# A fused transformer block on one core: the rescaling factors of online softmax by another route, part of the low halves on another engine, and loads reordered

## The chip, the cores and the metric

One Trainium2 chip, one core used. The metric is the device time of one execution of the program, in microseconds (us), as the median of three runs. Engines: PE is TensorE, DVE VectorE, ACT ScalarE, POOL GpSimd, SP SyncE (which here only issues DMAs). SBUF is the working memory (128 partitions), PSUM the accumulation memory (8 banks of 128 x 512 float32, named `s0 s1 t0 t1 k v o a` here).

## The reference, cut to what matters

Three layers are computed one after the other on a state `x` of 128 rows by 512 channels.

```python
# 1. cross-attention, 16 heads of 32 channels, 12,544 context rows
q = w8a8_linear(layernorm(x), wq, bq)      # rows of x and of wq quantised to +-127
k = cond @ wk.T + bk;  v = cond @ wv.T + bv  # in float32
o = softmax(q k^T / sqrt(32) + mask) v
x = x + w8a8_linear(o, wo, bo)
# 2. gated linear attention (8 heads), 3. mixture of 16 experts, top 2
x = x + gla(layernorm(x));  x = x + moe(layernorm(x))
```

The context is 25 MB, the experts' weights another 25 MB. Layer 1 takes most of the time.

## The kernel before

**Chunks and groups.** The context comes in 25 chunks (the first of 256 rows, the others of 512). Each chunk is copied by ACT into a high part `c_hi` (`split`, L749) and the remainder, `c_lo`, is made by POOL as `raw - c_hi` (L911). A projection is then three products of high and low parts, summed in PSUM (`project`, L456 for keys, L461 for values). A *group* is 12 matmuls that fill one bank: for a chunk `c`, groups 0 to 3 are the keys of four head groups, groups 4 to 7 the values of 128 rows each. The list `GROUPS` sets their order, and ACT copies each finished group into `k_ring` or `v_ring` (`evict`, L759 and L765), adding the key bias `bk_c`. PE alternates between banks `k` and `v` for groups.

**Blocks.** Chunks 0 and 1 are block 0, then three chunks make a block, and chunks 23 and 24 are block 8. For each of the 9 blocks, 16 units (4 head groups by 4 tiles of 32 rows of `x`) are worked through in 8 pairs. For pair `p`, PE does `score(2p)`, the first group due, `score(2p+1)`, `apply(p-2)` (the product of probabilities and values, L521, into bank `o`), and then the other groups due; `groups_at` sets how many groups stand ahead of a pair, so projections run ahead into the next block. `score` (L488) waits until the keys of its block and head group are evicted (`kept`), and, for each head, until DVE has finished with the bank (`masked`).

**DVE and ACT.** `mask_unit` (L989) adds the mask, keeps the running minimum of the negated scores and writes `prob`; `combine` (L1010 to L1016) makes the row maxima; ACT takes exponentials (`exponentials`, L784); DVE transposes them (`turn`, L1000) for `apply`.

**The head of a block.** Block `s` finds new maxima, so what was accumulated before has to be scaled. DVE takes the difference of maxima (`take_drop`, L1020), ACT its exponential (`make_factor`, L789), giving `factor`, 128 x 64: a column for each unit and head, and the same on each of the four sets of 32 partitions. The accumulator `acc` has the channels on its partitions, so PE turns the columns by 64 matmuls of 32 x 32 (`turn_columns`, L499), whose stationary operand is a column broadcast over 32 channels. This stands on PE right behind the block's first score. `rescale` (L1027) multiplies `acc` by bank `a` and the row sums by `factor`. `fold` (L1033, L1035) adds the new row sums and bank `o`.

**The end.** After the last unit, PE turns the last factor, applies the last two pairs and sums the row sums over partitions (L599). DVE inverts them (L1125), PE turns the 64 columns of `inv_l` as it turned the factor, and DVE multiplies `acc` by them (L1128). Then come the transposes of `acc` (L611), the bias `bv_b` (L1130), the quantisation and the output projection. `stay_warm` is a run of matmuls whose output nobody reads.

**The start.** SP issues all DMAs in order: `x`, the four pieces of `wk` with the first chunk behind the first piece, the identity, eight small ones for the biases `bq` and `bk` (L388), `wv`, `wq`, chunk 1, 16 pieces of mask, `wo`. POOL makes `wk_lo` of two pieces (DVE the other two), `c_lo` of chunk 0, `wv_lo` (L927), `c_lo` of chunk 1. DVE quantises `x` and `wq` (L961 to L972).

**Loads at the end.** The 16 experts (1.5 MB each) take 7 slots that lie on memory of layer 1. Experts 0 and 1 are loaded when all pairs of block 7 are applied, the weights of layer 2 when all groups are projected, experts 2 and 3 after the last score, 4 to 6 when everything is applied.

## Time and profile before

| | |
|---|---|
| three runs | 1004.17, 1005.69, 1005.93 us; median 1005.69 us |
| the profiled execution's own time | 1005.6 us |
| its span | 1003.9 us |
| PE busy | 947.2 us (94%), 15,619 matmuls |
| DVE busy | 753.9 us (75%) |
| ACT busy | 583.5 us (58%) |
| POOL busy | 199.6 us (20%) |
| mean granted clock of TensorE | 0.974 |

The profile covers one execution, and its times count from the start of the span. A matmul's end is modelled, so the distance between two starts tells more than a duration. A float32 matmul of 32 x 32 appears as two records. What stands in brackets behind an instruction is how long its engine was idle ahead of it and what ended that. "issue" there is time in which the engine waited for nothing that the profile shows.

### The profile page before, as it was taken

Reading aid. Unit: us, or ns where it says so; the run is one execution under the profiler, and the core shown is the slowest. Engines: PE = TensorE matmul, PEld = TensorE weight load, DVE = VectorE, ACT = ScalarE, POOL = GpSimd, SP = SyncE. Lnnn points to the kernel's source line nnn. Section 1 sums busy time; section 2 is a strip of 40 time slices with the busy share of each in tenths; the row PEclk is TensorE's granted clock in tenths of the full one; section 3 lists DMA queues with packets and bytes.
Section 4 is the critical chain, followed back from the end, with each engine's and each line's share of the span. In section 5 each row is a group of like instructions: output and inputs, shape, how many; then the busy total and the mean of one; then the engine's idle time right before and its main releaser. Section 6 shows DMA issues by size and latency. Waiting matters only on the chain.

```text
span 1003.9 us, 36328 instructions
## 1 busy us (share of the span) xinstructions
PE 947.2 (94%) x15619; PEld 681.7 (68%) x15619; DVE 753.9 (75%) x2013; ACT 583.5 (58%) x1556; POOL 199.6 (20%) x127
## 2 busy tenths in 40 slices
PE   4999999999999999999999999999999899588998
PEld 3777766777677776677676677777666575354886
DVE  5577657777777777767777777877789979756995
ACT  4265646664666466546656565556567655523874
POOL 5212202220222012201221121112111100001697
PEclk9999989999999999999999999999999989589999
DMA  8211211031112111211121111112111122950591
GB/s 214 91 45 44 33 46 44 4 74 44 45 44 34 45 44 46 32 44 44 46 32 44 44 52 27 44 45 57 21 44 45 23 77 86 306 190 1 170 357 49
DMA packets 85681, 69.73 MB, mean 69 GB/s; under 512 B 55424, under 2 KB 75792, under 8 KB 82064
## 3 DMA queue, kind: packets, MB, share of 16 engines
q1 hardware_dynamic: 85520, 67.42, 22.4%
...
## 4 chain that ended last, share of the span: by engine, by line
PE 77%; DVE 10%; POOL 4%; issue 4%; ACT 2%; SPq 1%; DMA 1%; POOLq 0%; DVEq 0%; ACTq 0%
PE bank_k L461 13%; PE bank_v L456 13%; PE bank_k L456 13%; PE bank_v L461 11%; PE bank_o L521 9%; PE bank_s L488 8%; POOL expert_lo L938 4%; DVE probT L1000 3%; DVE prob L989 3%; PE bank_s L710 2%; ACT prob L784 1%; PE bank_a L499 1%; PE bank_t L480 1%; PE bank_t L488 1%; DMA raw<-in_ctx_rest 1%
## 5 line engine op out<-in xcount | busy, mean ns | idle before, releaser
L784 ACT ACTIVATE prob<-prob,neg_max 128x384 f32<-128x384 f32 (+2 forms) x576 | 330.1, 576 | 253.4 <-DVE neg_max L1016 253.4
L989 DVE CUSTOM_DVE_ANT_0 prob<-bank_s,mask_sb,neg_max 128x384 f32<-128x384 f32 (+2 forms) x288 | 155.7, 578 | 174.8 <-PE bank_t L488 125.3
L911 POOL TENSOR_TENSOR c_lo<-raw,c_hi 128x512 fp32r<-128x512 f32 (+1 forms) x100 | 128.9, 1291 | 638.4 <-ACT c_hi L749 638.4
L1000 DVE STREAM_TRANSPOSE probT<-prob 128x1536 f32<-128x1536 f32 (+2 forms) x144 | 234.4, 1628 | 3.3 <-ACT prob L784 1.1
L989 DVE CUSTOM_DVE_ANT_0 prob<-bank_t,mask_sb,neg_max 128x384 f32<-128x384 f32 (+2 forms) x288 | 155.0, 575 | 0.0
L521 PEld LDWEIGHTS bank_o<-probT,v_ring 128*32 128x32 f32 x6272 | 95.3, 112 | 48.9 <-issue 41.0
L488 PE MATMUL bank_s<-k_ring,q_sb 32*32 32x384 f32 (+1 forms) x2048 | 112.4, 485 | 11.1 <-DVE nm_raw L989 5.6
L488 PE MATMUL bank_t<-k_ring,q_sb 32*32 32x384 f32 (+1 forms) x2048 | 115.6, 487 | 0.0
L521 PE MATMUL bank_o<-probT,v_ring 128*32 128x64 f32 x6272 | 107.5, 224 | 8.2 <-issue 5.9
L784 ACT ACTIVATION_READ_ACCUMULATOR prob<-prob,neg_max 128x1 f32 x576 | 109.0, 189 | 0.0
L456 PE MATMUL bank_k<-c_hi,wk_hi 128*128 128x512 f32 (+1 forms) x200 | 81.1, 405 | 14.9 <-POOL c_lo L911 14.9
L461 PE MATMUL bank_k<-wv_hi,c_hi 128*128 128x512 f32 x196 | 81.7, 417 | 1.8 <-issue 1.8
L456 PE MATMUL bank_v<-c_hi,wk_hi 128*128 128x512 f32 (+1 forms) x200 | 82.8, 414 | 0.1
L461 PE MATMUL bank_v<-wv_hi,c_hi 128*128 128x512 f32 x196 | 80.2, 409 | 0.2 <-ACT k_ring L759 0.2
L456 PE MATMUL bank_v<-c_lo,wk_hi 128*128 128x512 f32 (+1 forms) x200 | 79.3, 396 | 0.9 <-issue 0.9
L456 PE MATMUL bank_v<-c_hi,wk_lo 128*128 128x512 f32 (+1 forms) x200 | 78.7, 394 | 0.0
L456 PE MATMUL bank_k<-c_lo,wk_hi 128*128 128x512 f32 (+1 forms) x200 | 77.9, 390 | 0.0
L456 PE MATMUL bank_k<-c_hi,wk_lo 128*128 128x512 f32 (+1 forms) x200 | 77.7, 388 | 0.0
L461 PE MATMUL bank_k<-wv_lo,c_hi 128*128 128x512 f32 x196 | 77.3, 394 | 0.0
L461 PE MATMUL bank_k<-wv_hi,c_lo 128*128 128x512 f32 x196 | 76.9, 392 | 0.0
L461 PE MATMUL bank_v<-wv_lo,c_hi 128*128 128x512 f32 x196 | 76.7, 391 | 0.0
L461 PE MATMUL bank_v<-wv_hi,c_lo 128*128 128x512 f32 x196 | 76.5, 390 | 0.0
(233 smaller groups left out, 1456.5 us busy)
## 6 DMA issues: line engine op xcount, KB each, us to landing
...
```

The costliest lines, as they stand in the source:

```text
L456: mm = nc.tensor.matmul(to[:, 0:w], a[:, cc, k * P:(k + 1) * P], b[:, cc, 0:w], start=(m == 0), stop=(m == 11))
L461: mm = nc.tensor.matmul(to[:, :], keys, b[:, cc, :], start=(m == 0), stop=(m == 11))
L480: mm = nc.tensor.matmul(to[:, off:off + Q * n].rearrange("p (j a) -> p j a", j=n), q_sb[rows, g, Q * t:Q * (t + 1)], keys[:, :, Q * i:Q * ...
L488: mm = nc.tensor.matmul(to[:, 0:P * n].rearrange("p (n j a) -> p n j a", n=n, a=Q), q_sb[rows, g, Q * t:Q * (t + 1)], keys[:, :, :, Q * i: ...
L499: mm = nc.tensor.matmul(to[D * r:D * (r + 1), g * T + Q * t:g * T + Q * (t + 1)], src[0:Q, n:n + 1].to_broadcast([Q, D]), ident[0:Q, 0:Q], ...
L521: mm = nc.tensor.matmul(bank["o"][D * r:D * (r + 1), g * T + 2 * Q * half:g * T + 2 * Q * (half + 1)], v_ring[:, (first + j) % V_SLOTS, h ...
L710: mm = nc.tensor.matmul(ps_s[e % 2][:, :], a[:, c, :], b[:, :, c, :], start=(c == 0 and n == 0), stop=(c == CC - 1 and n == 2))
L784: nc.scalar.activation(held, held, ACT.Exp, bias=neg_max[s % 2][:, n:n + 1], scale=-1.0, accum_out=row_sum[s % 2][:, n:n + 1]).then_inc(pr ...
L911: nc.gpsimd.tensor_tensor(c_lo[c % 2][:, cc, 0:w], raw[c % 2][:, cc, 0:w], c_hi[c % 2][:, cc, 0:w].bitcast(F32), ALU.subtract)\
L938: nc.gpsimd.tensor_tensor(experts_lo[e % EXPERT_SLOTS][:, 2, :], experts_at[e % EXPERT_SLOTS][:, 2, :], down_hi[e % 3][:, :].bitcast(F32), ...
L989: nc.vector.tensor_tensor_reduce(out=prob[u % PROB_SLOTS][:, r, 0:w], in0=ps_head[r][:, 0:w], in1=mask_sb[:, t, 0:w], scale=-1.0, scalar=n ...
L1000: nc.vector.transpose(probT[p % 2][:, :, 0:tiles_of(s), Q * (u % 2):Q * (u % 2 + 1)], prob[u % PROB_SLOTS][:, :, 0:cols_of(s)] .rearrange( ...
```

## The change

1. **Turning the factor.** POOL writes `factor` out into a new buffer `spread` (four copies of 32 x 512, `spread_factor`), and PE turns that with four transposes of 128 x 128 in place of the 64 small matmuls. On PE the turn moves from behind the block's first score to behind `apply(p-2)`; on DVE `rescale` moves behind the second `mask_unit`. `spread` takes 2 KiB, for which the key ring loses one of its 13 pieces; the table `RING` is rewritten.
2. **Order at a block's head.** Key group 0 of a block's last chunk changes places with value group 7 of the chunk ahead, so it is no longer the last group projected before the block's first score. The `c_hi` parts of that chunk are made accordingly (`SPLITS`).
3. **The end.** `apply` of the second last pair goes ahead of the last turn. The inverse row sums are applied after the transposes of `acc`, where rows of `x` are on the partitions: four small reciprocals, one multiplication by a broadcast, and no turn of `inv_l`. The row sums are folded ahead of the addition of `bo_b`.
4. **Low parts.** For chunks 0 and 1 and for `wv`, POOL makes the first two of four low parts and DVE the last two.
5. **Bias loads** are issued by ACT's queue at its start.
6. **Expert loads.** All seven first experts are loaded when everything is applied.

```diff
-K_PIECES = 13
+K_PIECES = 12
...
-    GROUPS += [(_a, k) for k in range(8)] + [(_b, k) for k in (0, 1, 4, 5, 6, 7)] + [(_c, k) for k in (0, 1)]\
-        + [(_b, 2), (_b, 3)] + [(_c, k) for k in (4, 5, 6, 7, 2, 3)]
+    GROUPS += [(_a, k) for k in range(8)] + [(_b, k) for k in (0, 1, 4, 5, 6)] + [(_c, 0), (_b, 7)]\
+        + [(_c, 1), (_b, 2), (_b, 3)] + [(_c, k) for k in (4, 5, 6, 7, 2, 3)]
...
+SPLITS = {}
+for _c in range(2, NB):
+    for _k in range(CC):
+        _late = block_of(_c) < BLOCKS - 1 and _c == chunks_of(block_of(_c))[-1]
+        SPLITS.setdefault(first_group(_c) - (4, 3, 2, 2)[_k] if _late else first_group(_c) - 5 + _k, []).append((_c, _k))
...
@@ sync
-            for dst, src in ((bq_c, bq), (bk_c, bk)):
-                for r in range(HG):
-                    sp.dma_start(dst[D * r:D * (r + 1), :], src.rearrange("(d r) g -> r d g", r=HG)[r])\
-                      .then_inc(bias_landed, 16)
...
-            sp.wait_ge(applied, PAIRS * (BLOCKS - 1))
-            for e in range(2):
-                load_expert(e)
             sp.wait_ge(projected, ALL_GROUPS)
...
-            sp.wait_ge(scored, HEADS * ALL_UNITS)
-            for e in range(2, 4):
-                load_expert(e)
             sp.wait_ge(applied, ALL_PAIRS)
-            for e in range(4, EXPERT_SLOTS):
+            for e in range(EXPERT_SLOTS):
                 load_expert(e)
@@ tensor
             def turn_factor(s):
-                pe.wait_ge(factor_ready, s + 1)
+
+                pe.wait_ge(factor_spread, NT * (s + 1))
                 if s >= 1:
                     pe.wait_ge(scaled, 2 * s)
-                turn_columns(factor, bank["a"]).then_inc(factor_turned, 1)
+                for g in range(G):
+                    tr = nc.tensor.transpose(bank["a"][:, g * T:(g + 1) * T],
+                                             spread[:, g, :, :].rearrange("p r d -> p (r d)"), ident[:, :])
+                tr.then_inc(factor_turned, 1)
...
                 score(2 * p)
-                if p % PAIRS == 0 and p > 0:
-                    turn_factor(p // PAIRS - 1)
...
                 if p >= 2:
                     apply(p - 2)
+                if p % PAIRS == 0 and p > 0:
+                    turn_factor(p // PAIRS - 1)
...
+            apply(ALL_PAIRS - 2)
             turn_factor(BLOCKS - 1)
-            for p in range(ALL_PAIRS - 2, ALL_PAIRS):
-                apply(p)
+            apply(ALL_PAIRS - 1)
...
-            pe.wait_ge(inv_ready, 1)
-            turn_columns(inv_l, bank["s1"]).then_inc(inv_turned, 1)
...
-            pe.wait_ge(o_ready, 1)
+            pe.wait_ge(folded, BLOCKS)
@@ scalar
+            for dst, src in ((bq_c, bq), (bk_c, bk)):
+                for r in range(HG):
+                    act.dma_start(dst[D * r:D * (r + 1), :], src.rearrange("(d r) g -> r d g", r=HG)[r])\
+                      .then_inc(bias_landed, 16)
             act.wait_ge(dve_chain, 3)
@@ gpsimd
-                for cc in range(CC):
+                for cc in range(CC if c > 1 else CC // 2):
...
-            for c in range(CC):
+            for c in range(CC // 2):
                 pool.wait_ge(w_hi_ready, CC + c + 1)
...
+            def spread_factor(s):
+
+                pool.wait_ge(factor_ready, s + 1)
+                for tile in range(NT):
+                    rows = slice(Q * tile, Q * (tile + 1))
+                    per_head = factor[rows, :].rearrange("p (g t r) -> p g t r", g=G, t=NT)[:, :, tile, :]
+                    nc.gpsimd.tensor_copy(spread[rows, :, :, :], per_head.unsqueeze(3).to_broadcast([Q, G, HEADS, D]))\
+                      .then_inc(factor_spread, 1)
+
             for c in range(1, NB):
+                if c > chunks_of(1)[-1] and c == chunks_of(block_of(c))[0]:
+                    spread_factor(block_of(c) - 2)
                 split(c)
+            for s in range(BLOCKS - 2, BLOCKS):
+                spread_factor(s)
@@ vector
+            def split_rest(c):
+
+                w = NI * width_of(c)
+                for cc in range(CC // 2, CC):
+                    dve.wait_ge(ctx_hi_ready, CC * c + cc + 1)
+                    nc.vector.tensor_tensor(c_lo[c % 2][:, cc, 0:w], raw[c % 2][:, cc, 0:w],
+                                            c_hi[c % 2][:, cc, 0:w].bitcast(F32), ALU.subtract)\
+                      .then_inc(ctx_lo_ready, 1)
+
+            split_rest(0)
             link(rounded(xq[:, :], x_norm[:, :]))
...
+            for c in range(CC // 2, CC):
+                dve.wait_ge(w_hi_ready, CC + c + 1)
+                nc.vector.tensor_tensor(wv_lo[:, c, :], wv_nat[:, c, :], wv_hi[:, c, :].bitcast(F32),
+                                        ALU.subtract).then_inc(w_lo_ready, 1)
...
+            split_rest(1)
+            rounded(wq_q[:, :, :], wq_nat[:, :, :]).then_inc(quant_ready, 1)
...
+                mask_unit(2 * p + 1)
                 if q == 0 and s >= 1:
                     rescale(s - 1)
-                mask_unit(2 * p + 1)
...
-            nc.vector.reciprocal(inv_l[:, :], bank["s0"][:, 0:COLUMNS]).then_inc(inv_ready, 1)
-            dve.wait_ge(inv_turned, 1)
-            dve.wait_ge(folded, BLOCKS)
-            nc.vector.tensor_tensor(flat, flat, bank["s1"][:, :], ALU.mult).then_inc(o_ready, 1)
+            for tile in range(NT):
+                rows = slice(Q * tile, Q * (tile + 1))
+                sums = bank["s0"][rows, 0:COLUMNS].rearrange("p (g t r) -> p g t r", g=G, t=NT)[:, :, tile, :]
+                ins = nc.vector.reciprocal(inv_l[rows, :].rearrange("p (g r) -> p g r", g=G), sums)
+            link(ins)
```

**PE at the head of block 2**, as the program has it. Before, from the block's first score (L488) to the next projection (L456); `bank_a` is where the factor is turned:

```order
L456 MATMUL bank_k<-c_hi_73,wk_lo 128x512
L488 MATMUL bank_s<-k_ring,q_sb 32x384 x8
L488 MATMUL bank_t<-k_ring,q_sb 32x384 x8
L499 MATMUL bank_a<-ident,factor 32x32 x64
L456 MATMUL bank_v<-c_hi_73,wk_hi 128x512
```

In the change, from the second score (now L487) of the same pair on:

```order
L455 MATMUL bank_v<-c_hi_73,wk_lo 128x512
L487 MATMUL bank_s<-k_ring,q_sb 32x384 x8
L487 MATMUL bank_t<-k_ring,q_sb 32x384 x8
L513 MATMUL bank_o<-probT_80,v_ring 32x64 x48
L498 MATMUL bank_a<-ident,spread 128x128 x4
L455 MATMUL bank_k<-c_hi_72,wk_hi 128x512
```

The turn has moved from behind the first score, past one group, the second score and one application, and is 4 matmuls in place of 64.

**DVE at the start.** Before, from the normalised `x` to the quantised `wq`:

```order
L1064 TENSOR_SCALAR x_norm<-x_norm,col 128x512
L966 TENSOR_SCALAR x_norm<-x_norm 128x512
L967 TENSOR_SCALAR xq<-x_norm 128x512
L1068 TENSOR_TENSOR wk_lo<-wk_nat,wk_hi 128x4x128 x2
L1073 COPY x_scale_w<-col 128x128
L1074 CAST ident_bf<-ident 128x128
L961 TENSOR_REDUCE col<-wq_nat 128x4
L962 TENSOR_SCALAR col<-col 128x4
L963 RECIPROCAL col<-col 128x4
L972 TENSOR_SCALAR wq_nat<-wq_nat,col 128x512 x4
L966 TENSOR_SCALAR wq_nat<-wq_nat 128x2048
L967 TENSOR_SCALAR wq_q<-wq_nat 128x2048
```

In the change, the piece from the low parts of chunk 0 to those of chunk 1:

```order
L1074 TENSOR_TENSOR c_lo_76<-raw_74,c_hi_72 128x256 x2
L974 TENSOR_SCALAR x_norm<-x_norm 128x512
L975 TENSOR_SCALAR xq<-x_norm 128x512
L1082 TENSOR_TENSOR wk_lo<-wk_nat,wk_hi 128x4x128 x2
L1087 COPY x_scale_w<-col 128x128
L1088 CAST ident_bf<-ident 128x128
L1091 TENSOR_TENSOR wv_lo<-wv_nat,wv_hi 128x512 x2
L969 TENSOR_REDUCE col<-wq_nat 128x4
L970 TENSOR_SCALAR col<-col 128x4
L971 RECIPROCAL col<-col 128x4
L1096 TENSOR_SCALAR wq_nat<-wq_nat,col 128x512 x4
L1074 TENSOR_TENSOR c_lo_77<-raw_75,c_hi_73 128x512 x2
```

Six subtractions are new on DVE: two behind the scaling of `x`, two behind the small copies, two between the scaling and the rounding of `wq`.

**DVE at the end of layer 1.** Before, from the second last transpose on:

```order
L1000 STREAM_TRANSPOSE probT_81<-prob_83 128x4x8x32
L1027 TENSOR_TENSOR acc<-acc,bank_a 128x512
L1028 TENSOR_TENSOR l_sum<-l_sum,factor 128x64
L1000 STREAM_TRANSPOSE probT_81<-prob_84 128x4x8x32
L1122 TENSOR_TENSOR x_sb<-x_sb,bo_b 128x512
L1033 TENSOR_TENSOR l_sum<-l_sum,row_sum_59 128x64
L1035 TENSOR_TENSOR acc<-acc,bank_o 128x512
L1125 RECIPROCAL inv_l<-bank_s 128x64
L1128 TENSOR_TENSOR acc<-acc,bank_s 128x512
L1130 TENSOR_TENSOR t_139<-bank_t,bv_b 128x512
```

In the change:

```order
L1000 STREAM_TRANSPOSE probT_81<-prob_83 128x4x8x32
L1000 STREAM_TRANSPOSE probT_81<-prob_84 128x4x8x32
L1027 TENSOR_TENSOR acc<-acc,bank_a 128x512
L1028 TENSOR_TENSOR l_sum<-l_sum,factor 128x64
L1033 TENSOR_TENSOR l_sum<-l_sum,row_sum_59 128x64
L1148 TENSOR_TENSOR x_sb<-x_sb,bo_b 128x512
L1038 TENSOR_TENSOR acc<-acc,bank_o 128x512
L1154 RECIPROCAL inv_l<-bank_s 32x16 x4
L1157 TENSOR_TENSOR t_140<-bank_t,inv_l 128x512
L1160 TENSOR_TENSOR t_140<-t_140,bv_b 128x512
```

Both transposes now stand ahead of `rescale`, and the multiplication by the inverse has moved behind PE's transposes (it now writes `t0`, not `acc`).

## Rows read from the trace of the kernel before

**Rows 1.** The page, part 4: shares of the span in the chain that ended last.
```profile
PE 77%; DVE 10%; POOL 4%; issue 4%; ACT 2%; SPq 1%; DMA 1%; POOLq 0%; DVEq 0%; ACTq 0%
```
**Rows 2.** Stretches: busy us of PE, PEld, DVE, ACT, POOL; clock, DMA share, GB/s.
```profile
0.00:41.33 41.33, 24.42 (x145) 20.40 (x146) 23.75 (x39) 15.52 (x26) 18.44 (x18) 1.00 0.66 185
126.50:850.00 723.50, 707.66 (x12732) 502.94 (x12736) 560.33 (x1573) 438.07 (x1245) 103.19 (x80) 0.99 0.16 43
...
866.00:877.00 11.00, 4.31 (x208) 3.77 (x200) 7.20 (x19) 5.47 (x18) 0.00 (x0) 0.50 0.99 325
```
**Rows 3.** Timeline of PE, start: start us, us, what, idle before and its releaser.
```profile
12.48 0.55 PE L456 MATMUL bank_k<-c_hi,wk_hi 128*128 128x256 f32 x1 [12.48 <-POOL c_lo L911]
21.90 0.47 PE L461 MATMUL bank_k<-wv_hi,c_hi 128*128 128x512 f32 x1 [1.76 <-issue]
30.94 0.47 PE L456 MATMUL bank_k<-c_hi,wk_hi 128*128 128x512 f32 x1 [2.44 <-POOL c_lo L911]
```
**Rows 4.** Timeline of POOL, start.
```profile
8.64 3.69 POOL L911 TENSOR_TENSOR c_lo<-raw,c_hi 128x256 fp32r<-128x256 f32 x4 [0.71 <-ACT c_hi L749]
...
16.79 5.01 POOL L927 TENSOR_TENSOR wv_lo<-wv_nat,wv_hi 128x512 fp32r<-128x512 f32 x4 [2.94 <-ACT wv_hi L800]
24.28 6.51 POOL L911 TENSOR_TENSOR c_lo<-raw,c_hi 128x512 fp32r<-128x512 f32 x4 [2.48 <-ACT c_hi L749]
```
**Rows 5.** Timelines of SP's queue and of ACT, start.
```profile
6.84 1.82 SPq L388 DMA_DIRECT2D bq_c<-in_bq  x4
...
10.56 0.43 SPq L390 DMA_DIRECT2D wv_nat<-in_wvT  x1
...
0.80 1.28 ACT L792 ACT_TABLE_LOAD   x1 [0.80 <-PEq L1305]
...
23.57 1.15 ACT L749 ACTIVATE c_hi<-raw 128x512 fp32r<-128x512 f32 x2 [4.35 <-DMA raw<-in_ctx_rest]
```
**Rows 6.** Timeline of DVE: one form at the start and after layer 1.
```profile
7.27 0.95 DVE L1064 TENSOR_SCALAR x_norm<-x_norm,col 128x512 f32<-128x512 f32 x1
...
886.84 0.49 DVE L1132 TENSOR_SCALAR t<-t,col 128x512 f32<-128x512 f32 x1
```
**Rows 7.** Head of block 2: timelines of PE and ACT, and the chain.
```profile
226.85 0.56 PE L488 MATMUL bank_s<-k_ring,q_sb 32*32 32x384 f32 x8 [0.78 <-ACT k_ring L759]
...
227.52 1.57 PE L499 MATMUL bank_a<-ident,factor 32*32 32x32 f32 x128
...
226.70 0.25 ACT L789 ACTIVATE factor<-drop 128x64 f32<-128x64 f32 x1
...
229.09 2.94 PE bank_v L456 x12
```
**Rows 8.** Timeline of PE: four transposes, the work behind them, and an application.
```profile
88.49 0.66 PE L581 MATMUL bank_a<-ident,wo_scale_w 128*128 128x128 f32 x4
88.90 0.48 PE L461 MATMUL bank_k<-wv_hi,c_hi 128*128 128x512 f32 x1
...
256.99 1.55 PE L521 MATMUL bank_o<-probT,v_ring 128*32 128x64 f32 x96 [0.46 <-DVE probT L1000]
```
**Rows 9.** POOL's groups by form: count, busy us, mean ns, idle before.
```profile
L911 POOL TENSOR_TENSOR c_lo<-raw,c_hi 128x512 fp32r<-128x512 f32 x96 | 125.2, 1305 | 637.7 <-ACT c_hi L749 637.7
...
L933 POOL TENSOR_SCALAR_AFFINE_SELECT at_sb<-at_sb 128x1024 f32<-128x1024 f32 x1 | 1.1, 1091 | 125.1 <-DVE at_sb L1187 125.1
```
**Rows 10.** Timeline of PE: the head of block 8 and the end of layer 1.
```profile
803.04 1.93 PE L499 MATMUL bank_a<-ident,factor 32*32 32x32 f32 x128 [3.44 <-ACT factor L789]
...
870.45 1.93 PE L499 MATMUL bank_a<-ident,factor 32*32 32x32 f32 x128 [3.71 <-ACT factor L789]
...
877.43 2.35 PE L521 MATMUL bank_o<-probT,v_ring 128*32 128x64 f32 x76 [3.41 <-issue]
```
**Rows 11.** Timelines at the end of layer 1: ACT, DVE.
```profile
870.16 0.24 ACT L789 ACTIVATE factor<-drop 128x64 f32<-128x64 f32 x1
...
885.01 0.69 DVE L1130 TENSOR_TENSOR t<-bank_t,bv_b 128x512 f32<-128x512 f32 x1 [1.27 <-PE bank_t L611]
```

47 lines of the change are left out of this document (21 added, 26 removed), and 16 rows, old and new, of the table RING.

## The prediction

> **What bounds the kernel now.** I read the chain of waits first: PE holds 77% of it, and what is called issue 4% [rows 1]. The table of stretches then says where. Between 126.5 and 850 us PE is busy for 707.66 of 723.50 us, DVE for 560 and ACT for 438 [rows 2]: there, time is saved only by taking work or idle time from PE. At the start PE is busy for 24.42 of 41.33 us, and at the end of layer 1 for 4.31 of 11.00 at half the clock [rows 2]: there, waits decide. So I read the timelines of three places: the start [rows 3 to 6], the head of a block, which is alike in blocks 1 to 7 [rows 7, 8], and the head of block 8 with the end of layer 1 [rows 10, 11]. The sum is made against the profiled execution, which took 1005.6 us, 0.1 under the median of the runs.
>
> **The start.** PE waits three times for low parts: until 12.48, 21.90 and 30.94 [rows 3], each just behind the end of four subtractions on POOL (8.64 + 3.69, 16.79 + 5.01, 24.28 + 6.51) [rows 4].
>
> *First gate.* POOL now makes two of chunk 0's four parts, 1.85 us, and DVE two. Do the two engines run beside each other? One form took DVE 0.95 us while POOL worked and 0.49 us while POOL was idle [rows 6], so they cost each other time. DVE's two parts are half as wide as that form, 0.25 to 0.5 each. Moving the bias loads costs ACT something: four such issues took SP 1.82 us [rows 5], eight take ACT 3.6, and its table load, at 0.80 before [rows 5], now stands behind them and ends at about 5.7. The square root that it serves needed DVE's statistics anyway, so I put the delay of DVE's and POOL's first steps at 0.3 to 1. Both begin at about 8.9, and one after the other they need 1.85 + 0.75 = 2.6 at the most: ready between 10.7 and 11.5. I take 11.1: PE starts 1.3 us earlier. The Trainium skill (SBUF — State Buffer, "SBUF: two separate sides") says that DVE and GpSimd lock one pair of ports against each other for a whole instruction when both read SBUF so. By that rule nothing runs in parallel, and splitting the parts saves only as much as DVE is the faster of the two; without it the first gate would open at 10.7, 0.4 earlier than I take. The trace agrees with the rule, by 0.95 against 0.49.
>
> *Second gate.* PE's work ahead of it ended at 20.14 (21.90 less 1.76 idle [rows 3]), now 18.8. `wv` is asked for at 6.84 in place of 10.56 [rows 5], 3.7 us earlier, and DVE makes half of its low parts, so they are ready at about 18.5. Gate at 18.8, 3.1 earlier.
>
> *Third gate.* PE's own work between the gates is 30.94 - 2.44 - 21.90 = 6.6 us, so it comes to 25.4. Chunk 1 lands 3.7 us earlier too (its high parts waited for the DMA at 23.57 [rows 5]). POOL's half, 3.3 us, is ready at about 24. DVE's half stands behind `wq`, which also comes 3.7 us earlier; two parts of 0.49 to 0.95 then end at about 26.0. That is 4.9 earlier. Rounding `wq` now stands behind these parts and PE needs it one group later: up to 0.6 comes back. **Start: 4.3 us**; between 1.3 (only the first gate opens) and 5.5 (PE never waits again).
>
> **Heads of blocks 1 to 7.** PE stands idle for 0.78 us until ACT has evicted the last key group, then scores, then turns the factor for 1.57 us [rows 7]. In the new order the last group ahead is a value group, which no score waits for; the key group was evicted during it, so the 0.78 goes, and nothing is late in its place. Four transposes of 128 x 128 held PE for 88.90 - 88.49 = 0.41 us [rows 8]. Gain 7 x (0.78 + 1.57 - 0.41) = **13.6 us**. If the wait stays and the transposes take their full 0.66 [rows 8], it is 7 x 0.91 = 6.4; more than 14 is not there.
>
> The new wait is the one on `spread`. Behind it on PE are the other groups due, and DVE's `rescale` waits for the turn. ACT has the factor ready at 226.95 [rows 7]. PE scores at 226.07 (226.85 less 0.78) and comes to the turn after 0.67 for that score (to 227.52), 2.94 for a group, 0.8 for the second score and 1.55 for an application [rows 7, 8]: at 232.0. Four copies have 5.1 us, 1.27 us each. The nearest rows on POOL: 1305 ns for 512 elements from two inputs, 1091 ns for 1024 from one [rows 9], so 0.55 to 1.3 for 512 from one input, on fewer partitions. I take 0.8, nearer to the one-input row. Even 1.3 costs only 0.1 per head. POOL's next subtractions come later and it is idle for 638 of 1004 us [rows 9], so they lose nothing. On DVE, `rescale` comes to its place behind the second mask at about 233, when the turn is done. The smaller key ring costs nothing that I find: the rewritten table makes seven evictions wait for the score next to them, where six did.
>
> **Head of block 8.** Here PE waits 3.44 us for the factor and then turns for 1.93 [rows 10]. Now a group, a score and an application stand ahead of the turn. PE is free at 799.6, and the group ends at 802.6. The second score waits for DVE's mask, by my estimate until about 804.3, and the application ends at 805.9; the copies are ready at 803.04 + 3.2 = 806.2. Of 3.44 + 1.93 - 0.41 = 5.0 some 1.3 comes back in these waits: **3.7 us**, between 2.0 and 5.0.
>
> **The end of layer 1.** PE waits 3.71 us for the factor, turns it, and stands another 3.41 us in the middle of an application with nothing to wait for [rows 10]. All the while the DMAs are at 0.99 of their time with experts 2 and 3 [rows 2]. I read the 3.41 as PE's instructions being late behind those loads; the change moves them, so it goes. The new sequence: factor at 870.40 [rows 11], copies until 873.6, turn at the half clock 1.1 until 874.8, last application 1.9 until 876.7, with `rescale`, the row sums and `bo_b` on DVE beside it. Then `fold` 0.7, transposes 1.1 and the new multiplication 0.7, with 0.4 of handing over: the addition of `bv_b` begins at 879.6, where it was at 885.01 [rows 11]. **5.4 us**; if the 3.41 stays it is 2.0, and both waits together, 7.1, are the most.
>
> **The loads.** Seven experts are 10.5 MB; at the 325 GB/s of that stretch [rows 2] they land between 877 and 909. Layer 2 does not touch them except for conversions of the first two, and the other five are not needed before layer 3. I cost it at nothing; if the cover were gone it would be the rival on the tail below.
>
> **Sum:** 4.3 + 13.6 + 3.7 + 5.4 = 27.0, and 1005.6 - 27.0 = **978.6 us**. The lower ends together give 11.7 (993.9), the upper 31.6 (974.0).
>
> **Rivals.**
>
> *The heads' gain is half taken back.* PE is relieved, and DVE (77% busy in the blocks) or ACT becomes the last to be ready behind a head, as DVE is in block 8. For: DVE's steps at a head are in another order. Against: DVE has 163 idle us in 723. Half of 13.6 gone: 985.4.
>
> *The 3.41 is no matter of the expert loads.* Then it stays somewhere in the end: 982.0. For: "issue" names no cause. Against: it falls into the one stretch with the DMAs at 0.99. The Trainium skill (Runtime: NRT & Kernel Launch, "Instruction fetch mechanics") says that crossing a block of instructions is one DMA, mostly hidden. By that rule there would be nothing to gain here; the 3.41 us in the trace, with the DMAs full, speak against its holding at such a place.
>
> *The tail is slowed.* 10.5 MB in one burst make instructions or experts late in layer 2, where 4.5 MB were loaded before. One stall of the same kind and half another, 5 us: 983.6. Against: layer 2 has few instructions for a time in which many were fetched here.
>
> *The copies are slow.* At 1.6 us each, PE waits 7 x (6.4 - 5.1) = 9.1 at the heads and 3.2 more each at block 8 and the end: 994.1. For: no row shows a broadcast copy on POOL.
>
> *Slower than before.* The same place, with a price that decides: the gain of 27.0 is eaten when 7 x (4c - 5.1) + 2 x 4 (c - 0.8) = 27.0, at c = 1.92 us a copy; at 2.2 the kernel takes 1015.7 us. That needs POOL to be shut out by DVE's masks and transposes, and the 96 subtractions average 1305 ns beside them [rows 9].
>
> That the change does not do what it says: the first score waits for more than the key group. This is the lower end at the heads, within the range.
>
> **Chances.** Forecast (974 to 982) 0.62; half taken back 0.12; the stall stays 0.10; tail slowed 0.06; slow copies 0.08; slower 0.02. The range 973 to 990 leaves out the last two and what little lies below. A measurement here tells 0.2% from no change, 2 us: faster by more 0.97, within it 0.01, slower 0.02.
>
> **What would show it.** PE's first matmuls behind the three gates at about 11.2, 18.8 and 26; the first score at about 37 in place of 41.33. At heads 1 to 7 no idle time before the score, the copies under 1.27 us, no idle time before the transposes and 1.9 us less from block to block. In block 8 no wait over 1 us before the turn. At the end no "issue" over 1 us, and the addition of `bv_b` about 5.4 us nearer to the last mask. From there to the end of the program the same time as before, 119 us. I am wrong if a head saves under 1.5 us, if PE waits for `spread` in every block, or if the expert stage starts late.

## The result, and the profile after

The changed kernel took 971.75 us (median of four runs, 970.76 to 972.58), the kernel before 1005.81 us beside it: ratio 0.9658, 95% interval 0.9634 to 0.9683, 34.1 us faster. The forecast was 978.6 us, the range 973.0 to 990.0: right in sign, 7 us short, and the time lies 1.3 us below the range. The profiled execution has a span of 968.3 us.

First the page's chain, then the stretches that answer to [rows 2] (us; busy us of PE, PEld, DVE, ACT, POOL; clock, DMA share, GB/s).

```profile
PE 76%; DVE 12%; POOL 5%; issue 3%; ACT 1%; DMA 1%; SPq 1%; POOLq 0%; DVEq 0%; ACTq 0%
```
```profile
0.00:38.30 38.30, 24.20 (x150) 19.97 (x153) 26.47 (x45) 15.21 (x26) 10.65 (x12) 1.00 0.77 199
123.50:820.00 696.50, 691.73 (x11656) 489.51 (x11660) 559.74 (x1573) 435.09 (x1241) 122.68 (x112) 1.00 0.15 40
836.00:847.00 11.00, 6.55 (x200) 5.74 (x196) 8.20 (x24) 5.47 (x18) 2.44 (x4) 0.50 0.09 28
```

In the middle PE is now idle for 4.8 us in place of 15.8, with 1,076 fewer matmul records, and its clock is 1.00 in place of 0.99. To place the 35.6 us of the two spans I cut both at the same DVE instructions: the first mask (L989), the nine differences of maxima (`take_drop`, L1020; one stands ahead of each turn) and the addition of `bv_b` (before L1130, now L1160). Timelines of DVE, blocks 2 to 5 before, then blocks 2 to 4 and the end of the change:

```profile
224.55 0.18 DVE L1020 TENSOR_TENSOR drop<-neg_max,neg_max 128x64 f32<-128x64 f32 x1
321.80 0.18 DVE L1020 TENSOR_TENSOR drop<-neg_max,neg_max 128x64 f32<-128x64 f32 x1
419.06 0.18 DVE L1020 TENSOR_TENSOR drop<-neg_max,neg_max 128x64 f32<-128x64 f32 x1
519.43 0.18 DVE L1020 TENSOR_TENSOR drop<-neg_max,neg_max 128x64 f32<-128x64 f32 x1
```
```profile
215.87 0.18 DVE L1020 TENSOR_TENSOR drop<-neg_max,neg_max 128x64 f32<-128x64 f32 x1
311.34 0.18 DVE L1020 TENSOR_TENSOR drop<-neg_max,neg_max 128x64 f32<-128x64 f32 x1
406.82 0.18 DVE L1020 TENSOR_TENSOR drop<-neg_max,neg_max 128x64 f32<-128x64 f32 x1
...
840.51 0.18 DVE L1020 TENSOR_TENSOR drop<-neg_max,neg_max 128x64 f32<-128x64 f32 x1
...
849.83 0.69 DVE L1160 TENSOR_TENSOR t<-t,bv_b 128x512 f32<-128x512 f32 x1
```

A block took 97.25 us before (224.55 to 321.80) and takes 95.48 now, 1.77 less. But the block from 419.06 to 519.43 took 100.37: before, some heads cost more than others, and now none does. The account:

| stretch | before | change | gain | predicted |
|---|---|---|---|---|
| to the first `drop` | 125.09 | 121.89 | 3.2 | 4.3 |
| first to eighth `drop` (turns 1 to 7) | 676.94 | 655.58 | 21.4 | 13.6 |
| eighth to ninth (turn in block 8) | 67.32 | 63.04 | 4.3 | 3.7 |
| ninth to `bv_b` | 15.66 | 9.32 | 6.3 | 5.4 |
| from there to the end | 118.9 | 118.5 | 0.4 | 0 |

The head of block 2 in the change, which answers to [rows 7]: PE, then ACT, then POOL, and POOL's copies by form (busy us, mean ns).

```profile
217.32 0.55 PE L487 MATMUL bank_s<-k_ring,q_sb 32*32 32x384 f32 x8
...
221.98 1.56 PE L513 MATMUL bank_o<-probT,v_ring 128*32 128x64 f32 x96
223.47 0.65 PE L498 MATMUL bank_a<-ident,spread 128*128 128x128 f32 x4
223.88 0.48 PE L455 MATMUL bank_k<-c_hi,wk_hi 128*128 128x512 f32 x1
...
215.38 0.67 ACT L749 ACTIVATE k_ring<-bank_v,bk_c 128x512 f32<-128x512 f32 x1
...
218.23 2.61 POOL L930 COPY spread<-factor 32x512 f32<-32x512 f32 x4 [8.74 <-ACT factor L778]
...
L930 POOL COPY spread<-factor 32x512 f32<-32x512 f32 x36 | 21.9, 609 | 142.8 <-ACT factor L778 141.2
```

No bracket stands behind the score: its keys were evicted by 216.05 and PE doesn't wait. A copy takes 609 ns, POOL is done at 220.84, PE comes to the turn at 223.47 and holds it for 0.41 us. The steps here came in the order that was predicted, and a block saved 1.77 us where 1.94 was forecast. What the prediction did not count are the blocks that cost more than the others before. PE at the heads of blocks 1 and 4 of the kernel before, and two stretches:

```profile
128.72 0.64 PE L456 MATMUL bank_v<-c_hi,wk_hi 128*128 128x512 f32 x1
130.23 0.58 PE L456 MATMUL bank_v<-c_lo,wk_hi 128*128 128x512 f32 x1 [0.88 <-issue]
...
134.03 0.63 PE L456 MATMUL bank_v<-c_lo,wk_hi 128*128 128x512 f32 x1
134.46 0.63 PE L456 MATMUL bank_v<-c_hi,wk_lo 128*128 128x512 f32 x1
...
424.78 0.31 PE L499 MATMUL bank_a<-ident,factor 32*32 32x32 f32 x12 [1.27 <-issue]
```
```profile
130.00:140.00 10.00, 9.77 (x104) 6.73 (x104) 4.73 (x18) 0.69 (x1) 0.00 (x0) 0.71 0.01 2
420.00:430.00 10.00, 7.95 (x205) 5.47 (x205) 4.63 (x11) 3.90 (x13) 0.00 (x0) 0.83 0.01 3
```

Two things happen in or behind the 64 small matmuls. PE stands with nothing to wait for (0.88, 1.27), and it runs at the lower clock level: projections start 0.43 us apart (134.03 to 134.46) where 0.23 is normal, and the granted clock of the stretch is 0.71 or 0.83. The first also happens away from the turn. In block 5, 19 and 44 us after the turn's start, PE stands within an application, after 95 and 86 of its 96 records:

```profile
541.57 0.22 PE L521 MATMUL bank_o<-probT,v_ring 128*32 128x64 f32 x1 [0.50 <-issue]
...
566.18 0.41 PE L521 MATMUL bank_o<-probT,v_ring 128*32 128x64 f32 x10 [0.89 <-issue]
```

Beyond the ordinary cost of a block, block 1 holds 3.7 us, block 4 3.1, block 5 1.35 (these two stalls alone) and block 7 0.8: 9.0 in all. The lower clock is more than half of it: by the mean granted clock it gave away 3.4 us in block 1 and 1.7 in block 4. These are the theories that the experiments tell apart: **A**, the small matmuls cause both, as a burst of instructions (A1) or by their number (A2); **B**, something else about a head does (the order of the groups in the expectations of `e1_order` and `e2_turn`, the time of a turn in that of `e14_slow`); **C**, it is an accident of where the instructions lie; **D**, the place right behind a score does.

### The profile page after: what moved, and what is told of

The parts are those of the page before. It is cut to its first block, busy times and chain, and to the rows that moved or that the text cites. A ratio compares the mean times of both kernels' runs of the same rounds, so it can differ in the third digit from the quotient of the medians.

```text
span 968.3 us, 33889 instructions
## 1 busy us (share of the span) xinstructions
PE 928.8 (96%) x14373; PEld 665.2 (69%) x14375; DVE 757.6 (78%) x2022; ACT 581.6 (60%) x1556; POOL 214.0 (22%) x157
## 4 chain that ended last, share of the span: by engine, by line
PE 76%; DVE 12%; POOL 5%; issue 3%; ACT 1%; DMA 1%; SPq 1%; POOLq 0%; DVEq 0%; ACTq 0%
PE bank_k L460 15%; PE bank_v L455 15%; PE bank_k L455 11%; PE bank_v L460 9%; PE bank_o L513 9%; PE bank_s L487 8%; POOL expert_lo L946 4%; DVE probT L1000 4%; DVE prob L989 3%; PE bank_s L700 2%; PE bank_t L487 1%; DMA wq_nat<-in_wq 1%; PE bank_t L479 1%; ACT prob L773 1%; PE bank_s L479 1%
## 5 line engine op out<-in xcount | busy, mean ns | idle before, releaser
L989 DVE CUSTOM_DVE_ANT_0 prob<-bank_s,mask_sb,neg_max 128x384 f32<-128x384 f32 (+2 forms) x288 | 155.9, 579 | 148.8 <-PE bank_t L487 113.9
L989 DVE CUSTOM_DVE_ANT_0 prob<-bank_t,mask_sb,neg_max 128x384 f32<-128x384 f32 (+2 forms) x288 | 155.1, 576 | 0.0
L513 PEld LDWEIGHTS bank_o<-probT,v_ring 128*32 128x32 f32 x6272 | 94.9, 112 | 47.8 <-issue 35.6
L487 PE MATMUL bank_s<-k_ring,q_sb 32*32 32x384 f32 (+1 forms) x2048 | 112.7, 483 | 6.0 <-DVE nm_raw L989 5.9
L487 PE MATMUL bank_t<-k_ring,q_sb 32*32 32x384 f32 (+1 forms) x2048 | 116.0, 485 | 0.0
L455 PE MATMUL bank_v<-c_hi,wk_hi 128*128 128x512 f32 (+1 forms) x228 | 92.7, 407 | 0.4 <-DVE wk_lo L1082 0.4
L460 PE MATMUL bank_k<-wv_hi,c_hi 128*128 128x512 f32 x224 | 91.9, 410 | 0.3 <-issue 0.3
L460 PE MATMUL bank_k<-wv_lo,c_hi 128*128 128x512 f32 x224 | 87.6, 391 | 0.0
L460 PE MATMUL bank_k<-wv_hi,c_lo 128*128 128x512 f32 x224 | 87.4, 390 | 0.0
L455 PE MATMUL bank_k<-c_hi,wk_hi 128*128 128x512 f32 (+1 forms) x172 | 70.0, 407 | 11.9 <-DVE c_lo L1074 11.9
L460 PE MATMUL bank_v<-wv_hi,c_hi 128*128 128x512 f32 x168 | 68.6, 408 | 1.5 <-ACT k_ring L749 1.5
L946 POOL TENSOR_TENSOR expert_lo<-expert,down_hi 128x1024 fp32r<-128x1024 f32 x16 | 61.7, 3873 | 26.4 <-ACT down_hi L852 26.3
L455 PE MATMUL bank_k<-c_hi,wk_lo 128*128 128x512 f32 (+1 forms) x172 | 66.8, 389 | 0.0
L455 PE MATMUL bank_k<-c_lo,wk_hi 128*128 128x512 f32 (+1 forms) x172 | 66.8, 388 | 0.0
L460 PE MATMUL bank_v<-wv_lo,c_hi 128*128 128x512 f32 x168 | 65.6, 391 | 0.0
```

Of the source, the lines that this page charges most:

```text
L455: mm = nc.tensor.matmul(to[:, 0:w], a[:, cc, k * P:(k + 1) * P], b[:, cc, 0:w], start=(m == 0), stop=(m == 11))
L460: mm = nc.tensor.matmul(to[:, :], keys, b[:, cc, :], start=(m == 0), stop=(m == 11))
L487: mm = nc.tensor.matmul(to[:, 0:P * n].rearrange("p (n j a) -> p n j a", n=n, a=Q), q_sb[rows, g, Q * t:Q * (t + 1)], keys[:, :, :, Q * i: ...
L513: mm = nc.tensor.matmul(bank["o"][D * r:D * (r + 1), g * T + 2 * Q * half:g * T + 2 * Q * (half + 1)], v_ring[:, (first + j) % V_SLOTS, h ...
L946: nc.gpsimd.tensor_tensor(experts_lo[e % EXPERT_SLOTS][:, 2, :], experts_at[e % EXPERT_SLOTS][:, 2, :], down_hi[e % 3][:, :].bitcast(F32), ...
L989: nc.vector.tensor_tensor_reduce(out=prob[u % PROB_SLOTS][:, r, 0:w], in0=ps_head[r][:, 0:w], in1=mask_sb[:, t, 0:w], scale=-1.0, scalar=n ...
```

## The experiments

Ratios are to the kernel before beside each run (1005.8 to 1006.9 us), with 95% intervals. "Period" and "extra" are of the one execution that was profiled, which took 3.9 us more than the median for `e3_place`, 2.3 for `e5_after_small`, and lay within 1 us of it for the others; so about 14 and 13 fit the medians of these two better than the 18.2 and 15.0 of the table. "Period" is the distance of two `drop`s in an ordinary block, "extra" what the seven intervals hold beyond it: their sum less the change's 655.58, less 7 x (period - 95.48).

| run | turn of the factor | time, us | ratio | period | extra |
|---|---|---|---|---|---|
| before | 64 small, behind the score | 1005.8 | 1 | 97.25 | 9.0 |
| e1_order | the same, new group order | 994.49 | 0.9877 (0.9859 to 0.9895) | 96.40 | 4.8 |
| e2_turn | 4 transposes, old group order | 984.39 | 0.9787 (0.9768 to 0.9806) | 96.34 | 0.3 |
| e3_place | 64 small, behind the application | 1008.73 | 1.0015 (1.0003 to 1.0027) | 97.18 | 18.2 |
| e5_after_small | the same, all else as the change | 992.24 | 0.9851 (0.9807 to 0.9895) | 96.31 | 15.0 |
| e9_cut | 4 x 16 small, from the application on | 1003.71 | 0.9974 (0.9957 to 0.9991) | 99.06 | 5.5 |
| e13_cut2 | 4 x 16 small, from the score on | 989.92 | 0.9841 (0.9825 to 0.9858) | 96.95 | 4.4 |
| e14_slow | 16 transposes | 982.94 | 0.9765 (0.9749 to 0.9782) | 96.80 | -0.1 |
| change | 4 transposes | 971.75 | 0.9658 (0.9634 to 0.9683) | 95.48 | 0 |

### One part of the change at a time

`e1_order`: part 2 alone.

```diff
+    GROUPS += [(_a, k) for k in range(8)] + [(_b, k) for k in (0, 1, 4, 5, 6)] + [(_c, 0), (_b, 7)]\
...
+                for c, cc in SPLITS.get(n, ()):
+                    split(c, cc)
```

> The kernel before with part 2 alone (GROUPS, SPLITS, the new RING with 13 pieces). Prediction's step: the 0.78 us wait for the key group goes at 7 heads, 5.5 us in all, 1000.3 us, and the turn of the factor still takes 1.57 us. Theory A (the extra 8.9 us that the change gained at heads 1, 4, 5 and 7 belong to the 64 small matmuls): the stalls called issue and the half clock behind some turns stay, so 5.5 us and no more. Rival B (they belong to the order of the groups at a head): up to 14.4 us, 991.3. Rival C (they are an accident of where the instructions lie): anything between, with stalls at other heads than 1 and 4.

`e2_turn`: part 1 alone, with `spread` in free memory.

```diff
-                turn_columns(factor, bank["a"]).then_inc(factor_turned, 1)
+                for g in range(G):
+                    tr = nc.tensor.transpose(bank["a"][:, g * T:(g + 1) * T],
...
                 score(2 * p)
-                    turn_factor(p // PAIRS - 1)
...
                     apply(p - 2)
+                    turn_factor(p // PAIRS - 1)
```

> The kernel before with the turn of the factor alone changed (POOL's spread, four transposes behind the application, rescale behind the second mask; the inverse at the end is still turned by 64 small matmuls, and the key ring keeps 13 pieces). Prediction's steps: 7 x (1.57 - 0.41) = 8.1 us at the heads, 3.7 at block 8, about 1 lost at the end where the copies take longer than the small matmuls: 10.8 us, 994.9 us. Theory A: the stalls and half clocks at heads 1 and 4 go too, 8.9 us more: 986.0. Rivals B and C: 994.9, with stalls somewhere. The 0.78 us wait ahead of the first score stays at every head.

`e1_order` lies between A's 1000.3 and the 991.3 of the group order, `e2_turn` 1.6 us below A's 986.0 and 10 below the rivals'. The ordinary gains add up: 97.25 - 96.40 = 0.85 and 97.25 - 96.34 = 0.91 make 1.76 of the measured 1.77. The extra goes with the transposes (0.3 is left), and about half of it with the order alone, where the small matmuls stay; so part of it depends on what stands around them (C for that part).

`e3_place`: the 64 small matmuls, moved behind the application and nothing else.

> The kernel before with the 64 small matmuls kept but moved behind the application (and rescale behind the second mask). Theory A (their number makes the stalls): heads as before, block 8's wait of 3.44 us goes: 1002.4 us, with stalls behind some turns. Rival D (their place right behind a score makes the stalls): 8.9 us more, 993.5 us.

D falls, which had 993.5: it is 1008.7, with stalls inside six turns (0.70 to 1.90 us) and an extra of 18.2 in place of 9.0. A's 1002.4 had the stalls of before and is short by their growth.

`e4_loads`, `e7_end`, `e8_start`: part 6, part 3, and parts 4 and 5 alone.

> The kernel before with part 6 alone: all seven first experts loaded when everything is applied. Prediction's step: the 3.41 us stall called issue at the end of layer 1 goes, 1002.3 us, and the DMA share in that stretch falls from 0.99 to under 0.1. Rival (the stall has nothing to do with these loads): 1005.7 us with a stall of 3 us or more left. If the burst slows the tail, the time from the addition of bv_b to the end grows over 119 us.

> The kernel before with part 3 alone: second last application ahead of the turn, inverse row sums applied behind the transposes. The wait of 3.71 us for the factor is filled with an application (about 2 us), and the turn of the inverse (1.93), its two waits (0.65 and 0.90) and one multiplication go, against four small reciprocals and one multiplication: 4.5 us, 1001.2 us. The stall of 3.4 us stays, as the loads are there, in the last application or behind it. Rival: it goes with the turn of the inverse, 998 us.

> The kernel before with parts 4 and 5 (low parts shared with DVE, bias loads asked for by ACT). The changed kernel's first mask stood 3.08 us earlier than before's 42.13: 39.05, 1002.7 us. The prediction's terms gave 4.3. If other parts of the change helped at the start, it is less than 3.

They gave 1004.21 (0.9970, 0.9956 to 0.9984), 1002.04 (0.9962, 0.9938 to 0.9986) and 1003.47 us (0.9978, 0.9957 to 0.9998): by these ratios gains of 3.0, 3.8 and 2.2 us, each 0.4 to 0.9 less than expected. Of `e4_loads`'s gain 2.5 us lie between the ninth `drop` and `bv_b`, 0.9 less than the stall, and the tail behind `bv_b` takes 120.0 us in place of 118.9; in the change it takes 118.5, so I lay nothing on that. In `e8_start` the first mask stands at 38.54, 3.6 us before that of the kernel before.

### What makes the stalls at the heads

`e5_after_small`: the change, with the small matmuls at the new place.

```diff
-                for g in range(G):
...
-                tr.then_inc(factor_turned, 1)
+                turn_columns(factor, bank["a"]).then_inc(factor_turned, 1)
```

> The changed kernel with the 64 small matmuls in place of the four transposes, at the new place behind the application, and without POOL's spread; all else as in the change. Theory A (the small matmuls make instructions late and are followed by half clock): the turns themselves cost 7 x 0.9 = 6.3 us more, and stalls inside the turns and half clocks behind them, as in the run with the place alone, 5 to 17 more: 983 to 995 us. Rival C (the stalls of before were an accident of its layout): 978 us, no idle time of over 0.5 us called issue near a turn and no 10 us stretch under clock 0.97 between 130 and 770 us.

992.2 us, within A's range and 14 above C's. PE at its head 2:

```profile
224.20 0.62 PE L498 MATMUL bank_a<-ident,factor 32*32 32x32 f32 x49
226.73 0.87 PE L498 MATMUL bank_a<-ident,factor 32*32 32x32 f32 x79 [1.92 <-issue]
...
229.68 0.63 PE L455 MATMUL bank_k<-c_lo,wk_hi 128*128 128x512 f32 x1
230.10 0.63 PE L455 MATMUL bank_k<-c_hi,wk_lo 128*128 128x512 f32 x1
```

The stall of 1.92 us lies inside the turn, after 49 of 128 records; then half clock (0.42 apart). The change has neither, in the same surroundings. So C alone is not enough: with the same order around them, 64 small matmuls stall PE and four transposes don't.

`e9_cut`: the 64 in four portions of 16, behind the application and the next three half groups.

> The run of the changed kernel with the 64 small matmuls (992.2 us), their number and engine kept, but cut into four portions of 16: the first behind the application, the others behind the next three half groups (6 projections each). Theory A1 (the stalls come where PE gets through instructions faster than they are brought, in a burst of score, application and 128 small records): the turns still cost about 0.9 us more than transposes at 7 heads and block 8, without idle time of over 0.5 us called issue at a turn and without half clock behind it: 978 to 981 us. Theory A2 (it is the number of such instructions in all, however placed): 990 us or more, with stalls as before.

The time says A2, the trace doesn't: at turns 1 to 8 one stall over 0.5 us is left (0.72), beside one of 0.77 in an application of block 5, but a new wait stands in blocks 1 to 7, with the lower clock at it in two of them:

```profile
238.83 0.50 PE L460 MATMUL bank_k<-wv_hi,c_hi 128*128 128x512 f32 x1 [1.81 <-ACT k_ring L765]
```

The last portion ends at 234.6, DVE waits with `rescale` until then, and behind it the next maxima, the exponentials and, on ACT, the eviction for which PE waits 1.81 us. I had held the later turn to be harmless; the run says nothing on A. So it was made again.

`e13_cut2`: the portions behind the block's first score, the halves of the first group and the application, so that the turn ends where it does in the change. In outline:

```diff
                 score(2 * p)
+                turn_factor(p // PAIRS - 1, 0)
                 project(n, 0)
+                turn_factor(p // PAIRS - 1, 1)
                 project(n, 1)
+                turn_factor(p // PAIRS - 1, 2)
                 score(2 * p + 1)
                 apply(p - 2)
+                turn_factor(p // PAIRS - 1, 3)
```

> The changed kernel with 64 small matmuls in four portions of 16, behind the block's first score, each half of the first group and the application, so that the last ends where the transposes do and rescale isn't late. Theory A1 (a burst of instructions outruns their supply): the portions cost 4 x 0.4 less 0.4 = 1.2 us at each of 8 heads, no stall over 0.5 us and no half clock: 980 to 982 us. Theory A2 (their number in all): 988 us or more with stalls as in the run with all 64 in one place (992.2).

Against `e5_after_small` the extra falls from 15.0 to 4.4 us, the stalls at turns from up to 1.92 to at most 0.72, and no stretch of 10 us from 100 to 770 is under clock 0.97. Yet 989.9 us is A2's number and not A1's 980 to 982. Of the difference 4.4 us are the extra itself, which A1 as I had put it ruled out: stalls of 0.62 and 0.72 in the last portions of blocks 4 and 7, and of 0.75 and 1.18 in the two applications of block 5. The rest I had left out: a portion costs more than 0.4 less what the transposes take (period 1.47 over the change's, not 1.2), and in block 8 the first portion stands ahead of the group again and waits for the factor, which takes 3.3 us more than I counted:

```profile
792.62 0.65 PE L498 MATMUL bank_a<-ident,factor 32*32 32x32 f32 x32 [3.44 <-ACT factor L794]
```

`e14_slow`: each transpose of the change made four times.

```diff
-                for g in range(G):
+                for g in [g for g in range(G) for _ in range(4)]:
```

> The changed kernel with each of the four transposes made four times, 1.6 us of PE for a turn as the 64 small matmuls take, in a sixteenth... of the instructions of the kernel before's turn times four (16 in place of 64). Theories A1 and A2 (instructions): 8 x 1.2 = 10 us more than the changed kernel and no stalls: 981 to 982 us. Theory B (a long turn makes PE's clock fall or its followers late, whatever it is made of): 988 us or more, with clock under 0.97 behind turns.

```profile
224.29 1.97 PE L498 MATMUL bank_a<-ident,spread 128*128 128x128 f32 x16
```

982.9 us, 1 over A's forecast: the period grows by 1.32 us and the extra is nil. A turn that takes PE longer than the small matmuls did brings no stall and no half clock: B falls in this form too.

Neither A1 nor A2 has every number. What decides is where the stalls stand in PE's stream of instructions. The queue that brings instructions, in the page of the kernel before and of `e2_turn`:

```profile
q8 instruction: 122, 2.00, 0.8%
```
```profile
q8 instruction: 114, 1.87, 0.8%
```

A packet is 16.4 KB, and 2,198 fewer instructions are 8 packets less, about 275 to a packet by these counts. One turn of 64 small matmuls is 128 matmul records and as many weight loads, 256 instructions, about one packet in 1.2 to 1.5 us, where a packet otherwise lasts 8 us on average. Between the stall in `e3_place`'s turn 5 and its next one, in an application, stand 256 matmuls and 256 weight loads, and in that time two packets were brought (from 533.50 and 544.71 on):

```profile
532.43:547.01 14.58, 14.03 (x256) 10.24 (x256) 9.33 (x26) 6.88 (x19) 0.00 (x0) 0.88 0.22 75
```

This holds for all of them. The nine kernels with 64 small matmuls for the factor have, behind 100 us, 48 stalls of over 0.3 us called issue that the change hasn't (in block 1 most also show one of 1.13 us, which is the change's wait for DVE at the same place). Counted from the start, with weight loads and semaphore waits, the instructions ahead of the matmul that ends a stall are a multiple of 256 and 193 or 194 more, in all 48. In all 48 the last packet started 2.2 to 2.8 us before the stall ended, and the next 1.05 to 1.7 us after. So a stall is a wait for the next instructions to be brought. At the stalls within turns PE had got through the 256 ahead in 1.5 to 2.7 us; but it passed other boundaries as fast without a stall (2.35 us ahead of the one at 767.9 in the kernel before), so how soon is too soon is not shown.

The count also explains why the stalls stand at fixed places: after 116 records of turn 4 in `before`, `e1_order`, `e4_loads`, `e7_end` and `e8_start`, and after 49, 104, 67, 31, 122 and 42 records of turns 2 and 4 to 8 in both `e3_place` and `e5_after_small`. Theory A is right in that 64 small matmuls, 256 instructions in a row, take PE over a boundary in the shortest time (and worse with an application's 96 small records ahead of them). C is right in that the place of the boundaries decides where a stall comes, and two applications of block 5 have one too. The kernels with transposes show no such stall.

The Trainium skill (Runtime: NRT & Kernel Launch, "Instruction fetch mechanics") has instructions come in blocks of 16 KiB, 256 of them, at a cost that is mostly hidden. The sizes agree with the trace; the cost is hidden at most boundaries here, and not at these 48.

The clock is another matter. It falls without a stall at head 1 of `e1_order`, head 7 of `e4_loads` and head 5 of `e8_start`, and stays up behind the 1.88 us stall of `e5_after_small`'s head 5. A stretch of the last two:

```profile
518.00:528.00 10.00, 10.00 (x302) 7.59 (x274) 7.35 (x22) 2.64 (x9) 0.00 (x0) 0.83 0.02 4
```
```profile
520.00:530.00 10.00, 8.12 (x208) 6.10 (x196) 5.22 (x16) 3.76 (x11) 0.00 (x0) 1.00 0.01 3
```

From 100 to 770 us it never falls in a kernel with transposes, nor in `e13_cut2`; so the small matmuls in a row have a part in it, and what lowers it stays open.

### The end of layer 1

`e6_after_loads`: the change with the expert loads at their old places.

> The changed kernel with the expert loads as before (two when block 7 is applied, two after the last score, three when everything is applied). Prediction's step (loads make PE's instructions late at the end of layer 1): a stall called issue of 2.5 to 3.4 us comes back there, 974.3 to 975.2 us. Rival (it takes the loads and the 64 small matmuls together): no stall over 0.5 us, 971.8 us.

970.42 us (0.9654, 0.9615 to 0.9694): the loads cost nothing where no small matmuls are. PE at the end of layer 1, in `e4_loads`, `e7_end`, `e6_after_loads` and the change. The DMAs were at 0.17 of their time there in `e4_loads` (866 to 877; under 0.1 was expected) and at 0.83 in `e6_after_loads` (836 to 850).

```profile
875.97 2.35 PE L515 MATMUL bank_o<-probT,v_ring 128*32 128x64 f32 x76 [0.90 <-issue]
```
```profile
876.96 0.42 PE L498 MATMUL bank_a<-ident,factor 32*32 32x32 f32 x12 [3.65 <-issue]
```
```profile
843.87 1.12 PE L504 MATMUL bank_a<-ident,spread 128*128 128x128 f32 x4 [1.72 <-POOL spread L936]
844.92 1.94 PE L519 MATMUL bank_o<-probT,v_ring 128*32 128x64 f32 x64
```
```profile
844.30 1.11 PE L498 MATMUL bank_a<-ident,spread 128*128 128x128 f32 x4 [1.72 <-POOL spread L930]
845.34 1.94 PE L513 MATMUL bank_o<-probT,v_ring 128*32 128x64 f32 x64
```

The stall of 3.41 us [rows 10] needs both. It is one of the 48: it began at 874.02, and the packet that ended it started only at 874.95, where the packet of the 0.90 us stall in `e4_loads` had started before PE stopped. With the loads moved and the small matmuls kept it is 0.90, with another place in the order and the loads kept 3.65, with transposes and the loads kept it is gone.

### The start

`e10_sp_bias`: the change with the bias loads back on SP's queue. `e11_pool_bias`: on POOL's. `e12_best`: on POOL's, and the expert loads as before.

```diff
-                    act.dma_start(dst[D * r:D * (r + 1), :], src.rearrange("(d r) g -> r d g", r=HG)[r])\
+                    pool.dma_start(dst[D * r:D * (r + 1), :], src.rearrange("(d r) g -> r d g", r=HG)[r])\
```

> The changed kernel with the eight bias loads back on SP's queue (part 5 undone, part 4 kept). Prediction's step: wv and wq are asked for 3.7 us later, the second gate of PE opens late again, but ACT's table load is back at 0.8 us: first matmul 0.5 to 1 us earlier than 11.66, first mask 1 to 2 us later than 39.05, 973 us. Rival (DMAs are full from the first on, so the order of asking matters little): first mask at 38 to 39, 970.7 to 971.7 us.

> The changed kernel with the eight bias loads asked for by POOL's queue, which has nothing to do until 7.9 us. If ACT's eight requests (0.8 to 5.4 us) are what holds the first high parts, the first matmul stands at 10.7 to 11.2 in place of 11.66 and the first mask as much earlier: 971.2 us. Rival: POOL's own requests take it longer than ACT's, wk_lo and c_lo come later: 972 to 974 us.

> As the run with POOL's queue, and the expert loads as in the kernel before (that alone took 970.42 us, ratio 0.9654 beside 0.9658): 970 us. The loads cost nothing at the end of layer 1 where no small matmuls are.

971.32 us (0.9662, 0.9646 to 0.9678), 969.86 us (0.9649, 0.9633 to 0.9665) and 972.33 us (0.9669, 0.9653 to 0.9686). PE's first matmul and ACT's table load in the change, then in `e11_pool_bias`:

```profile
11.66 0.55 PE L455 MATMUL bank_k<-c_hi,wk_hi 128*128 128x256 f32 x1 [11.66 <-DVE c_lo L1074]
...
5.39 1.28 ACT L785 ACT_TABLE_LOAD   x1 [5.39 <-issue]
...
22.73 1.15 ACT L739 ACTIVATE c_hi<-raw 128x512 fp32r<-128x512 f32 x2 [4.15 <-DMA raw<-in_ctx_rest]
...
24.29 0.50 PE L460 MATMUL bank_v<-wv_hi,c_hi 128*128 128x512 f32 x1 [1.54 <-ACT k_ring L749]
...
27.89 0.47 PE L455 MATMUL bank_k<-c_hi,wk_hi 128*128 128x512 f32 x1 [0.23 <-DVE c_lo L1074]
```
```profile
9.66 0.55 PE L455 MATMUL bank_k<-c_hi,wk_hi 128*128 128x256 f32 x1 [9.66 <-DVE c_lo L1074]
...
0.81 1.28 ACT L781 ACT_TABLE_LOAD   x1 [0.81 <-PEq L1335]
...
22.36 1.15 ACT L739 ACTIVATE c_hi<-raw 128x512 fp32r<-128x512 f32 x2 [5.08 <-DMA raw<-in_ctx_rest]
```

ACT's eight requests cost the first gate 2.0 us here (1.3 in `e15_pool_again`), not the 0.3 to 1 of the prediction. Little of that reaches the first mask: 38.31 against 39.05, and 38.48 to 38.56 in six of the other kernels with ACT's queue. Chunk 1's high parts waited for its DMA until 22.36 in `e11_pool_bias`, 22.73 in the change and 22.88 in `e10_sp_bias`, and what follows goes by them: ACT evicts a key group only behind the first two of them, and PE waits 1.54 us for that, 3.6 us ahead of the third gate. `e12_best` was to be the best and is slower: its `wv` landed at 17.6 where `e11_pool_bias` had it at 14.3, with the first mask at 41.5 in place of 38.3, though it was asked for only 0.7 us later. PE's clock also was 0.86 from 6 to 30 us, where it was 1.00 in `e11_pool_bias`. Nothing in the edit explains this; it stays open, and it bounds how much a difference of 1 us at the start says.

`e15_pool_again` and `e16_change_again`: the two once more, side by side.

> The changed kernel with the bias loads on POOL's queue once more, beside the changed kernel on the same chip: first matmul at 9.7, first mask at 38.3, 969.9 us; faster than the changed kernel by 1 to 2 us. Rival: the same within 0.5 us, since the DMAs set the second and third gate either way.

> The changed kernel itself, on the same chip as the run with POOL's queue: 971.5 us, ratio 0.9655.

970.05 us (0.9645, 0.9625 to 0.9664) and 971.13 us (0.9655, 0.9640 to 0.9670): POOL's queue is 1.1 us faster by the medians, and 0.9 by the ratios of the first time, with intervals that overlap. The first masks stand at 38.34 and 38.48. Likely a small gain, not shown.

## Why the prediction was right or wrong

**The heads of blocks 1 to 7: the step that failed.** "Gain 7 x (0.78 + 1.57 - 0.41) = 13.6 us ... more than 14 is not there." The ordinary part was 7 x 1.77 = 12.4. The wait of 0.78 went, worth 0.85. The turn gave 0.91 and not 1.16: it held PE for 1.50 us (227.52 to 229.02), and about 0.2 of it had hidden the end of the score, which now takes 0.87 to the next projection where it was 0.67. Above that came 9.0 us of stalls and half clock: 7.6 in blocks 1, 4 and 7 and 1.35 at two applications of block 5. I took the head of block 2 for all seven ("alike in blocks 1 to 7") and put the rest at nothing; it is the cheapest kind. The mean clock of 0.974 (0.987 in the change) was there to be followed to heads 1 and 4, and the stalls called issue to those and to block 5, and I didn't.

**The start, over-estimated:** 3.2 for 4.3. The first gate opened at 11.66 (predicted 11.2), since ACT's requests delayed it more than I allowed. The second opened at 19.76 (predicted 18.8), when PE came to it. The third opened at 27.9 (predicted 26.0), and only 0.23 us of that was a wait at the gate: PE had waited 1.54 us before, for an eviction on ACT behind chunk 1's high parts, in the stretch that I had counted as PE's own 6.6 us of work. I moved the landings of `wq` and chunk 1 by the 3.7 us that they are asked for earlier, with the DMAs already at 0.66 of their time in that stretch [rows 2]; its high parts could start 0.84 us earlier (22.73 for 23.57), and 1.5 in `e16_change_again`. The bias move shows no gain: without it the whole takes 971.3, with it 971.1 to 971.8; so the split of the low parts brought nearly all.

**Block 8, right in its mechanism and low by 0.6:** 4.3 for 3.7, within 2.0 to 5.0. No wait stands ahead of its turn; copies of 0.65 us in place of 0.8 make part of the difference.

**The end, 6.3 for 5.4, with half of the reason wrong.** The sequence came as written, with shorter copies. But "I read the 3.41 as PE's instructions being late behind those loads; the change moves them, so it goes" names one of two conditions. PE's instructions were late behind those loads, as their packets show, but `e6_after_loads` shows that moving the loads was not needed once the transposes were there.

**The rivals.** Slow copies and slower than before fell at 609 ns. The heads' gain taken back, the stall that stays and the tail slowed didn't come; the tail was 0.4 us shorter. The range failed because no case in it let a block save more than the head of block 2 had to give.
